# Two cross-attention stages: the order of value products, normalization and copies

## The diff under test

Four orders are changed; no instruction is added or removed. TensorE makes the values ahead of the turn in slots 0 and 2, in slot 2 ahead of the ranks too. ScalarE makes all four key copies (slot 0) and the value rows (slot 2) ahead of the turned probabilities. VectorE takes stats in slot 1 ahead of the normalization, and in slot 3 joined and the route's statistics, which have moved into a method of their own, `vector_early`.

```diff
@@ -2035,6 +2035,9 @@
+    def vector_early(self, v, i):
+        pass
+
     def vector(self, v, i, s):
         pass
 
@@ -2192,9 +2195,11 @@
+    def vector_early(self, v, i):
+        if 0 <= i - 2 < GROUPS:
+            self.vector_stats(v, i - 2)
+
     def vector(self, v, i, s):
-        if s == 3 and 0 <= i - 2 < GROUPS:
-            self.vector_stats(v, i - 2)
         if s == 0 and 0 <= i - 3 < GROUPS:
             self.vector_apply(v, i - 3)
...
@@ -2516,8 +2521,8 @@
                     if s == 0:
                         route.turned_out(pe, i - 1)
                         group(i + 1, make_k)
+                        group(i - 1, lambda g: values(g * 2 + 1))
                         tile(n, turn)
-                        group(i - 1, lambda g: values(g * 2 + 1))
...
@@ -2526,9 +2531,9 @@
                     if s == 2:
                         route.logits_out(pe, i)
                         group(i + 1, make_v)
+                        group(i, lambda g: values(g * 2))
                         tile(n, turn)
                         route.tensor(pe, i, s, lambda: pe.wait_ge(v_out, min(i + 2, GROUPS) * 2))
-                        group(i, lambda g: values(g * 2))
...
@@ -2598,18 +2603,16 @@
                 def slot(n, i, s):
                     tile(n, exp)
                     if s == 0:
-                        group(i + 1, k_parts, range(0, 2))
+                        group(i + 1, k_parts, range(0, J))
                     if s == 1:
                         group(i + 1, q_parts)
+                    if s == 2:
+                        group(i + 1, value_rows)
                     if s == 3:
                         group(i + 2, z_out)
                     tile(n, turned)
-                    if s == 0:
-                        group(i + 1, k_parts, range(2, 4))
                     if s == 1:
                         group(i - 1, o_out)
-                    if s == 2:
-                        group(i + 1, value_rows)
                     route.scalar(act, i, s)
...
@@ -2673,14 +2676,15 @@
                     if s == 1:
+                        group(i + 2, stats)
                         group(i - 1, normalize, 1)
-                        group(i + 2, stats)
...
                     if s == 3:
+                        group(i + 3, lambda g: joined.vector(v, g))
+                        route.vector_early(v, i)
                         group(i, normalize, 0)
-                        group(i + 3, lambda g: joined.vector(v, g))
                     route.vector(v, i, s)
                     tile(n + 1, shift)
```

## What the kernel has to compute

```python
x = x + jnp.tanh(g_xattn[2]) * _L2_xattn_ref(_layernorm(x), ctx, ctx, mask, w_q, b_q, ..., w_o, b_o)
x = x + jnp.tanh(g_ffn[2]) * _L2_ffn_ref(_layernorm(x), gamma, beta, router_w, W1, W2)
x = x + jnp.tanh(g_xattn[3]) * _L3_xattn_ref(_layernorm(x), ctx, padding, Wq, ..., ln2_b)
x = x + jnp.tanh(g_ffn[3]) * _L3_ffn_ref(_layernorm(x), Wq, routers, ..., Wout_b)
```

```python
qh = (q @ w_q.T + b_q).reshape(batch, q_len, 16, 8).transpose(0, 2, 1, 3)     # keys, values alike
score = jnp.einsum('bhqd,bhkd->bhqk', qh, kh) / jnp.sqrt(8.0)
score = jnp.where(mask == 0, -1e9, score)
attn = jax.nn.softmax(score, axis=-1)
out = jnp.einsum('bhqk,bhkd->bhqd', attn, vh).transpose(0, 2, 1, 3).reshape(batch, q_len, 128)
return out @ w_o.T + b_o
```

## Where the time went without the edit

| what | us |
|---|---|
| median of 3 runs | 2786.68 |
| lowest, highest run | 2780.58, 2786.93 |
| span of the profiled execution | 2897.0 |
| stage l2 in it | 453 |
| stage l3 in it | 391 |

### Its profile

How to read it: one execution, slowest core, us unless ns; L and a number is a source line. 1 busy time by engine, 2 the same in 40 slices (tenths; PEclk the granted TensorE clock), 3 DMA queues, 4 the chain that set the end, 5 groups by cost and what they waited for, 6 DMA issues and landing times. The chain is left out here.

```text
span 2897.0 us, 59646 instructions
## 1 busy us (share of the span) xinstructions
PE 2275.3 (79%) x20218; PEld 1760.5 (61%) x20218; DVE 1835.0 (63%) x5797; ACT 1197.1 (41%) x2400; POOL 1173.9 (41%) x1364
## 2 busy tenths in 40 slices
PE   4888799687729999995887786089974888879776
PEld 1455522286628888883655554089972665558665
DVE  7688667688746666664885676210014677864588
ACT  1566334244313333333654453034423555655332
POOL 4455268523451111114334444523335555435611
PEclk6788899788759999996997787589995899989898
DMA  7200011332010000003101100122221111100001
GB/s 207 93 19 20 29 44 45 103 108 61 22 55 24 24 24 24 24 16 109 29 25 34 30 27 23 43 64 71 71 80 39 32 35 35 27 2 10 7 26 33
DMA packets 153438, 129.78 MB, mean 45 GB/s; under 512 B 18996, under 2 KB 131390, under 8 KB 152392
## 3 DMA queue, kind: packets, MB, share of 16 engines
q1 hardware_dynamic: 130120, 92.31, 10.7%
q0 software_dynamic: 12288, 25.45, 3.0%
q10 hardware_dynamic: 10752, 8.39, 0.9%
HBM read 79.99 MB, written 46.10 MB: 44 GB/s over the span
## 5 line engine op out<-in xcount | busy, mean ns | idle before, releaser
L1826 PE MATMUL scores<-l1ffn_x_t,l1ffn_w 128*128 128x256 f32 x888 | 230.5, 383 | 0.0
L1791 POOL COPY l1ffn_w<-l_w_ahead 128x1032 f32 x74 | 75.2, 1047 | 347.3 <-DVE l1ffn_hid L1899 339.6
L1914 DVE SCALAR_TENSOR_TENSOR l1ffn_acc<-bank,l1ffn_xs,l1ffn_acc 128x128 f32<-128x128 f32 x518 | 157.9, 347 | 71.5 <-PE bank L1838 66.2
L2649 DVE TENSOR_REDUCE l_top<-scores 128x16 f32<-128x1024 f32 x128 | 155.5, 1215 | 61.3 <-DMA l1mix_ctx<-in_ctx 35.7
L2580 ACT ACTIVATE l_probs_t<-bank 128x512 f32<-128x512 f32 x256 | 140.6, 596 | 124.8 <-PE bank L237 109.0
L1838 PEld LDWEIGHTS bank<-l_w_ahead,l1ffn_hid 128*128 128x128 f32 x1184 | 178.3, 191 | 15.4 <-issue 0.3
L1838 PE MATMUL bank<-l_w_ahead,l1ffn_hid 128*128 x1184 | 179.6, 274 | 0.1
L3038 DVE COPY l2ffn_y<-bank 128x512 f32<-128x512 f32 x34 | 23.5, 692 | 241.8 <-PE bank L2943 241.8
L2509 PE MATMUL bank<-l_v_blocks,l_probs_t 128*64 128x18 f32 x4096 | 155.9, 220 | 21.8 <-issue 20.2
L237 PEld LDWEIGHTS bank<-ident,l_probs 128*128 128x128 f32 x1024 | 135.2, 158 | 59.1 <-issue 44.2
L2509 PEld LDWEIGHTS bank<-l_v_blocks,l_probs_t 128*64 128x64 f32 x4096 | 144.6, 150 | 37.9 <-issue 35.1
(11 more groups left out here) (497 smaller groups left out, 5848.3 us busy)
## 6 DMA issues: line engine op xcount, KB each, us to landing
l2ffn_xs<-scratch_l_in SPq DMA_DIRECT2D x136, 64.0 KB, 1.8
scratch_l_out<-l2ffn_y SPq DMA_DIRECT2D x34, 256.0 KB, 2.3
x_all<-scratch_x SPq DMA_DIRECT2D x32, 256.0 KB, 4.2
l_ctx_t<-in_ctx_t SPq DMA_DIRECT2D x32, 256.0 KB
l_w_ahead<-in_l_w SPq DMA_DIRECT2D x3, 2048.0 KB, 15.1
l1ffn_xs<-scratch_l_in SPq DMA_DIRECT2D x37, 136.0 KB, 2.2
scratch_l_out<-l1ffn_acc SPq DMA_DIRECT2D x37, 128.0 KB, 1.8
x_all<-in_x SPq DMA_DIRECT2D x16, 256.0 KB, 5.7
```

Source lines behind the costliest of these rows:

```text
L1826: mm = pe.matmul(bank[1 + m % HB][:, part * TP:(part + 1) * TP], w13[:, j % WR, k, c:c + P], x_t[:, j % 2], start=True, stop=True)
L1914: v.scalar_tensor_tensor(out=acc[:, j % 2, t, :], in0=bank[5 + p % 2][:, c:c + D], scalar=xs[:, j % RING, t, D + e:D + e + 1], in1=acc[:, ...
L2649: v.tensor_reduce(peak, raw, AX.X, ALU.max).then_inc(topped, 1)
```

## A guess before measuring

The prediction took a loop of waits between engines in the two cross-attention stages, chiefly VectorE waiting for TensorE's value products, as the bound; 44 + 21 + 21 = 86 us profiled, 83 scaled, gave 2704 us, range 2685 to 2725 (wide 2665 to 2755).

## Timing with the edit

Change in run time: -1.7%.

| | median us | lowest to highest |
|---|---|---|
| before, 4 runs | 2786.22 | 2780.58 to 2786.93 |
| changed, 4 runs | 2736.15 | 2732.66 to 2741.04 |
| ratio | 0.9833 | 95% interval 0.982 to 0.9845 |

The change saves 50 us by the medians, 1.7% by the ratio. At 2736 it lies 32 us above the forecast of 2704: outside the forecast's own range of 2685 to 2725, inside the wide one of 2665 to 2755.

The account below looks back on a forecast made before the run.

Parts of the forecast that it names:

- the slower rival: TensorE's turn waits for ScalarE's exponential, 2.05 us twice a round in 32 rounds; 2830 us, chance 0.08.
- The other signs: Later stage's rounds from 23.9 to about 20 us, its mean clock above 0.90, both stages from 844 to about 760 us.
- The ranks: Earlier stage, slot 2 of even rounds: ranks product stops waiting for value rows; 4.2 us five times, 21 us.
- The other waits of the earlier stage: 19 further VectorE waits for value products in the earlier cross-attention stage, 1.1 us each: 21 us, range 0 to 41.
- The later stage: Later cross-attention stage: rounds 1 to 12 gain 3.5 us each, 42 us; with the last rounds 44 us.
- 0.9 + 1.6: Later stage, per round: waits at the reciprocal removed, 0.9 us in slot 1 and 1.6 us in slot 3.
- the 1.7 of the clock: Later stage, per round: a 3.4 us stretch at half clock after TensorE's idle costs 1.7 us, gained if it goes.
- the 110 us: Excess of the profiled execution over the unprofiled median; gains were carried to the median by 0.962.
- the clock's rival: The clock still falls and the small waits stay: 51 us gained, 49 scaled, 2738 us; chance 0.20.
- Keys copied first: Slot 0, ScalarE: four key copies together ahead of the turned probabilities; taken at nothing, hidden by the value products.
- VectorE as the only bound: All waits at the reciprocal but the last go, 131 us, 126 in the median's: 2661 us; chance 0.12.
- my bound by the scores: VectorE and TensorE's scores share the limit; later-stage scores end 0.92 us ahead of the reduce.

Follow-up runs that it names:

- the second execution of the kernel before: The kernel before, unedited, profiled once more after the result; the execution took 2780.71 us and its profile spans 2778.9 us.
- the first execution: The profiled execution of the kernel before on which the prediction rests; it spans 2897.0 us, against a median of 2786.68 us for the unprofiled runs.
- z applied first: The changed kernel with one swap: in slot 2 VectorE applies the layer norm to z ahead of the tail's own normalization; 2718.86 us.
- the choice split: The changed kernel with z applied first and four steps of the second choice moved from slot 1 to slot 0 of the earlier stage's even rounds; 2714.29 us.

## Afterwards

### Why the prediction was right and wrong

**The direction held, and the mechanism in part.** The waits at the reciprocal fell from 73.6 to 3.7 us, the ranks product waits no more for the value rows, TensorE's turn waits for an exponential for 3.7 us in the earlier and 2.8 us in the later stage (the slower rival needed 2.05 us in 64 slots), and the reduce took over 6.7 us, not as much as was saved. The other signs that I had named say nothing: rounds below 22 us and a clock above 0.90 were there in the second execution of the kernel before (20.8 us, 0.95), and set against the first one, the stages (692 us in place of 844) would have looked like nearly twice the forecast gain.

**The ranks: 21 us predicted, 23 found.** Four even rounds fell from 30.2 to 30.7 us to 25.8 to 26.7, by 4.3 on average against 4.2, and the last even one by 6.2. In all 23.4 us. That is the gain of these rounds by all three orders, and how much of it is the ranks' wait is not shown: in the same rounds TensorE's order alone gains 19.7 us, VectorE's alone 13.1, ScalarE's alone 13.1. The placing of the choices, which I took to be hidden behind join, statistics and normalization, does wait, 1.8 us in four rounds; that is inside these numbers. My "over 2 us, which hide it" was wrong.

**The other waits of the earlier stage: 21 predicted, 8 found.** The stage lost 31.4 us, 23.4 of it in the even rounds. I counted 19 waits in the first execution. The second has 14 at the reciprocal in all, 44.0 us against 85.5 (71.8 + 13.7).

**The later stage: 44 predicted, 12 found.** This is the step that failed, and it failed twice. First, the terms of a round, 0.9 + 1.6 and the 1.7 of the clock, were read from an execution whose rounds took 23.7 us. The second one's take 20.8, with 1.70 us of waits in a round and no lowered stretch in most, where I had counted on 2.5 from the waits and up to 1.7 more from the clock. I noted the 110 us and scaled by 0.962, as though they were spread evenly; 109 of 118 us of the difference between the two executions lay in the two stages of the argument. Scaling spread over the whole program what sat where I was reading. Second, the change gave the time back in the stretched z group, 1.70 us in most rounds and 18.0 us over the stage. I had taken every instruction of VectorE at its old length. With z applied first the later stage gains 346.8 - 317.5 = 29 us, still 15 short of the 44.

**The sum.** 12.1 + 23.4 + 8.0 = 43.5 us in the traces, in place of 86. The 44 us that I had for the later stage were 32 too many, and they are most of what was missed. 2736 is in the range only because the range took in the clock's rival and the bounds of the small waits; that it came to 2 us of the rival's 2738 is luck. The spans differ by 39.6; the part ahead of the earlier stage, which the change doesn't touch, is 5.7 us longer in the trace of the changed kernel, and its end varies by 12 us among the kernels run here.

**Keys copied first: nothing predicted, 12 alone and 17 with the rest.** The term stood at nothing because the copies were thought hidden. No loss came, but a gain was missed: with the values ahead of the turn, TensorE asks for keys and rows sooner, and ScalarE has to have them out (in the earlier stage 13.7 us of waits for keys without this order, 0.9 with it).

**The rivals.** That the clock still falls gave 2738, the number that came out, but by another way: it expected the lowered stretch to remain and cost, while the second profile of the kernel before shows no such stretch in most rounds, and the changed kernel has one of 3.4 us in all rounds behind the first. VectorE as the only bound (2661) was right of the later stage: there the rounds end at 19.2 us with TensorE's and ScalarE's orders alone, and over 12 rounds VectorE waits 0.7 us for scores. TensorE's weight loads are busy for 160.85 of these 240 us, VectorE for 227.26. The rule of the Trainium skill (Trainium Kernel Development and Optimization, Performance Expectations), that the busy share of weight loads is the better measure of TensorE, thus pointed to the right engine there, and my bound by the scores, 0.92 us away, was not the one met.

**The rival that was missing.** I had named GpSimd's load only as "busy 199 of 391 us" and asked what waits for it. I never asked what it does to VectorE's own instructions when they run together, though the change moved VectorE's work against it in slots 1 and 3.

### What to carry to other kernels

When a profiled execution is longer than the runs, find in which stage the excess sits before any wait in that stage is priced, and profile once more if it can be had. Once a wait has been removed, look for instructions whose own duration changed: a queue without idle time can still be slower, and only the mean length of a group shows it. Orders on several engines that cover the same wait don't add up (33, 29 and 12 us alone, 50 together, 58 for TensorE's and ScalarE's, each by its own kernel before), so each should be tried with the others in place.

### What the hardware showed that was not expected

**VectorE and GpSimd take turns.** The four z instructions took 2.82 us beside GpSimd's product of 1.28 us and 1.12 without it; eight additions with two inputs took 3.01 beside GpSimd's pass of 1.28 and 2.20 without it. In each group the loss falls on one instruction, which ends just after GpSimd's does: the last z instruction less than 0.1 us after the product, and the first addition, 1.11 us long in place of 0.34, 0.15 us after the pass. The reduce from PSUM took 1.21 us beside the same kind of pass (2288.65 and 2288.71 above), its usual time, so it isn't the overlap as such that costs. The z group lost 1.70 us, more than the product lasts, and its last instruction began 0.7 us ahead of the product. It began within a gather that GpSimd was issuing (2286.35 to 2287.33), and such a gather by itself holds a z instruction up. In the kernel before profiled again:

```profile
2318.27 0.55 DVE L212 TENSOR_SCALAR l_z<-x_all,l_ln_mv,l_ln_rstd 128x128 f32<-128x128 f32 x1
```

```profile
2317.66 1.13 POOL L1940 DMA_INDIRECT l_gathered<-scratch_l_out,l_slot  x1 [0.17 <-issue]
```

It takes 0.55 us in place of 0.34 and ends 0.02 us after the gather, as 9 of the 56 z instructions of that stage do. So the last z instruction of the changed kernel, which at 0.34 us would have ended at 2287.01, can have waited for what was left of the gather and then for the product, which together account for the 1.70. The Trainium skill (SBUF — State Buffer, Who interferes with whom) says that a pair of ports is shared by VectorE and GpSimd as an exclusive lock, that VectorE's tensor_scalar can take it, and that an instruction with two SBUF inputs contends with GpSimd's reads. This case's trace agrees in that the group ends right after the product, and the additions right after the pass. No run here shows the lock itself, and why the z instruction did not finish in the 0.03 us between the gather and the product stays open.

**The clock in the earlier stage.** TensorE at the half clock worked without a gap for 10 us after a stretch with 2.65 us of idle, and the value products cost 3.56 us in place of 2.05. What decides when it falls was not settled: with the choice split, the lowered stretches became fewer and some changed their places.
